# Attention by pairs of heads and 1024 queries, with part of the output projection, norms and router beside it

## The chip, the cores and the metric

The kernel runs on one core of one Trainium2 chip. The metric is the device time of one execution in microseconds, the median of several runs. Beside it stands one profiled execution, from which all rows of the trace come.

## What is computed

A block of a transformer in float32 on x of shape (2, 2048, 256): attention with 16 heads of 16 dimensions, then a mixture of 8 experts (the best 2 of each token) beside one shared expert.

```python
x = x + _layernorm(attn(_layernorm(x)))
x = x + _layernorm(ffn(_layernorm(x)))

def attn(x):                                   # B=2, S=2048, C=256, H=16, Dh=16
    qkv = (x @ w_qkv).reshape(B, S, 3, H, Dh)
    q, k, v = ...                              # each (B, H, S, Dh)
    q = _layernorm(q, q_gamma, q_beta)
    k = _layernorm(k, k_gamma, k_beta)
    att = softmax(einsum('bhsd,bhtd->bhst', q, k) / sqrt(Dh))
    return (att @ v as (B, S, C)) @ w_proj

def ffn(x):                                    # E=8, K=2, hidden 512
    shared_out = (silu(xf @ sw1) * (xf @ sw3)) @ sw2
    rw, sel = top_k(xf @ router_w.T + experts_bias, K)
    cw = softmax(rw), spread over the experts
    moe_out = sum over e of cw[e] * (silu(xf @ w1[e]) * (xf @ w3[e])) @ w2[e]
    return moe_out + shared_out
```

## The kernel before

`build` runs four stages one after the other: `project_first` (norm, q, k, v of the first batch element), `attention`, `project_and_route`, `experts`. A second path for inputs with large logits is skipped with these inputs. Each stage is a block: all engines meet before the next begins. Within a stage every engine runs its own program, written by `pipelined`: a list of stages with lags over rounds and steps; engines meet only at semaphores. There is no planner; the order is the order of the code.

`attention` has 16 rounds of 64 steps (`STEPS`). A round takes two heads, 32 steps (`GS`) each; I call 32 steps a unit. A step is one block of 128 keys against 1024 queries (`c` picks which half of the 2048): TensorE writes scores into one of three PSUM tiles `sc` (L668), ScalarE takes the exponential of 128x1024 into `pr` (L769), and four steps later (`LAG`) TensorE multiplies by V, every second step for two at once (L684), into four groups of 32 rows of `acc`. A unit's last values therefore come in step 3 of the next unit. After that VectorE copies `acc` (L785), TensorE turns it (L701), and VectorE keeps it in `O` (L793).

SyncE loads each unit into one of two buffers (`load`, `load_halves`): eight Q transfers (L556) and eight K transfers (L557) of 16 rows each, since the array's rows hold four copies of the 16 dimensions in high and low halves, and one V transfer (L636). All count on `loaded[s]`, and the first scores of a unit wait for all 17. A load waits on `pv_done`, that is until the unit before last in its buffer has had its last values. In the first eight rounds the projection of the second batch element runs beside the attention: TensorE works at fixed steps of the round (10, 14 to 34, 43 and 47; L718, L728, L739, L754) into the PSUM tile `side`, VectorE takes it from there (L805 to L858), and SyncE stores the result (L644, L647). SyncE's order in a round is load unit 0, load unit 1, the stores, so the load of the next round's unit 0 stands behind the stores, which wait for the work of steps 43 to 48.

`project_and_route` handles 32 tiles of 128 tokens in 8 groups of four: divide by the softmax's sums (L1615, L1620), turn (L1485, L1538), project (L1496), norm (L1631 to L1554), residual on GpSimd (L1577), norm again (L1659), store to `XN` (L1591), turn (L1507, L1564) and router scores `z` (L1518, L1668). SyncE first issues the eighteen transfers of W1 and W3 (L1586). `experts` begins with 16 tiles for the shared expert, then the routed ones.

Of the kernel before, what the change touches and what calls it, by code (L numbers as in the profile page):

```python
# [11 lines left out]
ALU = mybir.AluOpType  # L12
# [42 lines left out]
def pipelined(eng, stop, steps, stages, peel=0, start=0, drain=True):  # L55
# [17 lines left out]
    if drain:  # L73
        for s in range(max(lag for lag, _ in stages)):
            for lag, stage in stages:
                if s < lag:
                    stage(stop + (s - lag) // steps, (s - lag) % steps)
# [466 lines left out]
HALF_LOADS = 16  # L544


def load_halves(sp, dr, bh, Q, K, loaded):


    b, h = bh // H, bh % H  # L550
    qv = dr["QT"].rearrange("(i h d) (b c j n) -> h b i j d c n", h=H, d=DH, b=B, c=HALVES, j=2)
    kv = dr["KT"].rearrange("(i h d) (b n) -> h b i d n", h=H, d=DH, n=S)
    for j in range(2):
        for u in range(4):
            rows = slice(j * SIDE + u * DH, j * SIDE + (u + 1) * DH)
            sp.dma_start(Q[rows, :].rearrange("p (c n) -> p c n", c=HALVES), qv[h, b, u % 2, j]).then_inc(loaded, 16)  # L556
            sp.dma_start(K[rows, :], kv[h, b, u // 2]).then_inc(loaded, 16)  # L557


def attention(nc, dr, sb):  # L560
# [9 lines left out]
    with ExitStack() as ctx:  # L570
# [5 lines left out]
        Q = [sbuf(f"Q{i}", [P, HALVES * QC], F16) for i in range(2)]  # L576
        K = [sbuf(f"K{i}", [P, S], F16) for i in range(2)]
        V32 = [sbuf(f"V32_{i}", [P, KT, VZ], F32) for i in range(2)]
# [12 lines left out]
        V2 = sbuf("V2", [P, H, G1, VZ], F32)  # L591
        sc = [ctx.enter_context(nc.psum_tensor(f"sc{i}", [P, 2 * QC], F32)) for i in range(SCORES)]
# [22 lines left out]
        stored2 = sem("stored2")  # L615
        ROUNDS = B * H // 2
# [5 lines left out]
        TURN = LAG + 4  # L622
        X_AT, QK_AT, V_AT, TQ_AT = 10, ((14, 18), (22, 26)), (30, 34), (43, 47)
# [3 lines left out]
        def _(sp):  # L627
            def load(r, s):

                wait(sp, pv_done, r * PV + (s - 1) * KT)  # L630
                if isinstance(r, int) and r == FIRST_ROUNDS and s == 0:
                    sp.wait_ge(stored2, 48 * FIRST_ROUNDS)
                bh = 2 * r + s
                load_halves(sp, dr, bh, Q[s], K[s], loaded[s])
                b, h = bh // H, bh % H
                sp.dma_start(V32[s][:].rearrange("p (g t) w -> p g (t w)", t=G1),  # L636
                             dr["VF"].rearrange("p (b g) h w -> p b h g w", b=B)[:, b, h]).then_inc(loaded[s], 16)
# [18 lines left out]

        @block.tensor
        def _(pe):
            def scores(r, s):
                n = r * STEPS + s  # L660
                head, k, c = s // GS, s % GS // HALVES, s % HALVES
                if s % GS == 0:
                    pe.wait_ge(loaded[head], 16 * (HALF_LOADS + 1) * (r + 1))

                wait(pe, exp_done, n - SC_BACK[s] + 1)
                for j in range(2):
                    rows = slice(j * SIDE, (j + 1) * SIDE)
                    ins = pe.matmul(sc[SC[s]][:, j * QC:(j + 1) * QC], K[head][rows, k * P:(k + 1) * P],  # L668
                                    Q[head][rows, c * QC:(c + 1) * QC], start=True, stop=True)
                ins.then_inc(scores_ready, 1)  # L670

            def values(r, s):
# [3 lines left out]
                head, k = s // GS, s % GS // HALVES  # L676
                if k == 0:

                    wait(pe, acc_out, r * GR + head)
                pe.wait_ge(exp_done, n + 1)  # L680
                for c in range(HALVES):
                    for j in range(2):
                        i = 2 * c + j
                        ins = pe.matmul(acc[i * VZ:(i + 1) * VZ, :], V32[head][:, k, :],  # L684
# [4 lines left out]
            def turn(r, s, beside):  # L689
# [6 lines left out]
                if beside and s == GS - 1:  # L696
                    pe.wait_ge(part_taken, PARTS * r + 4)
                elif beside:
                    pe.wait_ge(part_taken, PARTS * (r + 1))
# [4 lines left out]
            def turn_beside(r, s):  # L704
                turn(r, s, True)

            def turn_alone(r, s):
                turn(r, s, isinstance(r, int) and r < FIRST_ROUNDS)
# [35 lines left out]
            def turn_qk(r, s):  # L744
                for h in range(2):
                    if s == TQ_AT[h]:
# [5 lines left out]
                        for m in range(KD):  # L752
                            for t in range(G1):
# [4 lines left out]
            pipelined(pe, FIRST_ROUNDS, STEPS, [(0, scores), (LAG, values), (TURN, turn_beside), (0, turn_x),  # L758
                                                (0, project_qk), (0, project_v), (0, turn_qk)], peel=1, drain=False)
            pipelined(pe, ROUNDS, STEPS, [(0, scores), (LAG, values), (TURN, turn_alone)], start=FIRST_ROUNDS, peel=1)  # L760
# [14 lines left out]
        def _(v):  # L775
            ordinary = v.value_load(sb["ordinary"][0:1, 0:1], min_val=0, max_val=1)
            second_stats(v, Link(v, stats2_link), sb)
# [81 lines left out]

            heads = [(LAG + 1, take), (TURN + 1, keep)]  # L860
            pipelined(v, FIRST_ROUNDS, STEPS, heads + [(0, norm_x), (0, take_x), (0, take_qk), (0, normalise),
                                                       (0, take_v), (0, split_qk)], peel=1, drain=False)
            pipelined(v, ROUNDS, STEPS, heads, start=FIRST_ROUNDS, peel=1)
# [422 lines left out]
def general_attention(nc, dr, sb, sems):  # L1286
# [6 lines left out]
    with ExitStack() as ctx:  # L1293
# [95 lines left out]
        def _(v):  # L1389
            for i in range(2):  # L1390
                v.memset(K[i][PAIR:CROWS, :], 1.0).then_inc(ones, 1)
            out = sb["O"][:, HALVES:].rearrange("p (r g c) j q d -> p r g c j q d", r=ROUNDS, g=GR)
# [9 lines left out]
            def keep(r, s):  # L1402
# [4 lines left out]
                for c in range(HALVES):  # L1407
                    ins = v.tensor_copy(
                        out[:, r, s // GS, c].rearrange("p j q d -> p q j d"),
# [15 lines left out]
def project_and_route(nc, dr, sb):  # L1425


    with ExitStack() as ctx:
# [38 lines left out]
        rw_turned = sem("rw_turned")  # L1467
        rw_ready = sem("rw_ready")
        w_in = sem("w13_in")
# [3 lines left out]
        ROUNDS, STEPS3 = GROUPS // 2, 2  # L1473
# [3 lines left out]
        def _(pe):  # L1477
# [44 lines left out]

            for k in range(KD):
                ins = pe.transpose(Z[:, k, :], sb["rw"][:, k * P:(k + 1) * P], sb["ident"][0:E, 0:E])
            ins.then_inc(rw_turned, 1)
            pe.wait_ge(rw_ready, 1)
            pipelined(pe, ROUNDS, STEPS3, [(3, turn_xn(0)), (0, turn_att), (3, turn_xn(1)), (0, project),
                                           (3, route)], peel=3)

        @block.scalar  # L1530
        def _(act):
# [855 lines left out]
```

## Times and profile before

| what | us |
|---|---|
| median of three runs (1843.19 to 1845.02) | 1844.91 |
| the profiled execution | 1846.56 |
| its span, first to last instruction | 1844.8 |
| `project_first`, 0 to about 88 | 88 |
| `attention`, about 88 to 1080.6 | 993 |
| `project_and_route`, 1080.6 to 1195.9 | 115 |
| `experts`, 1196.1 to 1844.8 | 649 |

Over the span TensorE is busy 1680.7 us (91%), ScalarE 1218.8 (66%), VectorE 518.2 (28%), GpSimd 208.1 (11%). A share of the whole span averages stages with different limits; it has to be read by stretches. In a timeline row the numbers are the start and the time covered in us, then engine, line, operation, output and inputs, the count of merged instructions, and in brackets how long the engine was idle before and what released it. SPq is SyncE's queue of DMA issues.

### The profile page before, as it was taken

To read this page: it belongs to the slowest core of one execution; us is meant where nothing else is said; L and a number is where in the kernel's file an instruction comes from. 1 tells how busy PE (TensorE), PEld (TensorE's weight loads), DVE (VectorE), ACT (ScalarE), POOL (GpSimd) and SP (SyncE) were. 2 spreads that over 40 slices of the span, in tenths; PEclk is the share of its full clock that TensorE was granted. 3 is DMA by queue.
4 is the path that set the end of the run, shared out by engine and by line. 5 is a ranking of instruction groups with operands and counts; after the bars stand their busy time and mean duration, and the time that the engine had idled before them with its cause. 6 is when DMAs were issued, how large, how long until landed. Compare 5 with 4: busy or idle time off the path is not lost. (4 is left out here: it accounts for less than half of the span.)

```text
span 1844.8 us, 30963 instructions
## 1 busy us (share of the span) xinstructions
PE 1680.7 (91%) x9530; PEld 698.9 (38%) x9531; DVE 518.2 (28%) x1464; ACT 1218.8 (66%) x1511; POOL 208.1 (11%) x354
## 2 busy tenths in 40 slices
PE   6679999999999999999999977699999999999994
PEld 4412222222222112121221236556666666666652
DVE  6631232222122000000000038555111111111388
ACT  3579999999999999999999953233222222222341
POOL 2100000000000000000000002211222222221373
PEclk9889999999999999999999987699999999999997
DMA  4412112211221211011111051141111111111353
GB/s 161 144 41 70 47 34 57 68 45 34 57 63 37 53 32 46 23 46 27 41 34 34 23 203 48 57 144 41 46 45 45 45 45 45 45 44 47 91 159 114
DMA packets 119014, 114.54 MB, mean 62 GB/s; under 512 B 47912, under 2 KB 102448, under 8 KB 118960
## 3 DMA queue, kind: packets, MB, share of 16 engines
q1 hardware_dynamic: 110560, 91.29, 16.7%
q0 software_dynamic: 7824, 22.55, 4.2%
q8 instruction: 27, 0.44, 0.1%
q14 instruction: 27, 0.22, 0.0%
q10 hardware_dynamic: 576, 0.03, 0.0%
HBM read 77.12 MB, written 36.70 MB: 62 GB/s over the span
## 5 line engine op out<-in xcount | busy, mean ns | idle before, releaser
L769 ACT ACTIVATE pr<-sc 128x1024 f32<-128x1024 f32 x1024 | 952.8, 1155 | 34.1 <-PE sc L668 32.8
L684 PE MATMUL acc<-pr,V 128*32 128x512 f32 x4096 | 546.4, 606 | 7.0 <-DVE acc_sb L785 6.2
L668 PE MATMUL sc<-Q,K 64*128 64x512 f16 x2048 | 366.3, 386 | 69.1 <-DMA V<-VF 24.5
L668 PEld LDWEIGHTS sc<-Q,K 64*128 64x128 f16 x2048 | 87.2, 93 | 576.7 <-ACT pr L769 520.9
L1991 PE MATMUL Y<-W,hT 128*128 (+1 forms) x832 | 198.7, 382 | 1.6 <-DVE O L2090 1.1
L1967 PE MATMUL GP<-W,xsT 128*128 (+1 forms) x416 | 197.6, 598 | 0.0
L1971 PE MATMUL UP<-W,xsT 128*128 (+1 forms) x416 | 195.9, 593 | 0.0
L785 DVE COPY acc_sb<-acc 128x512 f32<-128x512 f32 x32 | 22.1, 692 | 530.8 <-PE acc L684 530.8
L2043 ACT ACTIVATE hT<-HT 128x512 f32<-128x512 f32 x104 | 62.1, 597 | 164.0 <-PE HT L1980 164.0
L1991 PEld LDWEIGHTS Y<-W,hT 128*128 128x128 f32 x832 | 151.1, 192 | 19.4 <-issue 2.9
L2075 DVE TENSOR_TENSOR h<-h,UP 128x512 f32<-128x512 f32 x104 | 71.5, 687 | 278.2 <-PE UP L1971 278.1
L2037 ACT ACTIVATE h<-GP 128x512 f32<-128x512 f32 x104 | 62.1, 597 | 131.8 <-PE GP L1967 131.7
L684 PEld LDWEIGHTS acc<-pr,V 128*32 128x32 f32 x4096 | 80.8, 108 | 158.9 <-issue 112.6
L1577 POOL TENSOR_TENSOR x<-x,y 128x1024 f32 x8 | 19.7, 2463 | 1071.4 <-ACT y L1554 1071.4
L2030 ACT ACTIVATE xsT<-XT 128x256 f32<-128x256 f32 x104 | 39.8, 383 | 140.9 <-PE XT L1948 140.9
L1971 PEld LDWEIGHTS UP<-W,xsT 128*128 128x128 f32 x416 | 79.4, 191 | 100.3 <-issue 100.3
L1967 PEld LDWEIGHTS GP<-W,xsT 128*128 128x128 f32 x416 | 71.5, 192 | 50.5 <-issue 50.3
L1980 PEld LDWEIGHTS HT<-ident,h 128*128 128x128 f32 x416 | 51.9, 141 | 59.5 <-issue 53.3
L1907 POOL DMA_INDIRECT xs<-XN,unit_ids x72 | 70.9, 984 | 23.0 <-issue 22.7
L2084 DVE COPY ys<-Y 128x256 f32<-128x256 f32 x88 | 37.4, 425 | 124.0 <-PE Y L1991 123.9
L1980 PE MATMUL HT<-ident,h 128*128 128x128 f32 x416 | 62.9, 274 | 4.1 <-DVE h L2075 4.1
L1924 POOL DMA_INDIRECT O<-YS,rows x64 | 64.0, 1001 | 18.7 <-issue 17.5
(225 smaller groups left out, 1029.8 us busy)
## 6 DMA issues: line engine op xcount, KB each, us to landing
K<-KT SPq DMA_DIRECT2D x256, 64.0 KB, 2.1
YS<-ys SPq DMA_DIRECT2D x88, 128.0 KB, 1.7
VF<-V SPq DMA_DIRECT2D x16, 512.0 KB, 2.7
Q<-QT SPq DMA_DIRECT2D x256, 32.0 KB, 1.9
V<-VF SPq DMA_DIRECT2D x32, 256.0 KB, 2.9
W<-in_L_ffn_w SPq DMA_DIRECT2D x16, 512.0 KB, 11.0
KT<-HL SPq DMA_DIRECT2D x16, 256.0 KB, 2.6
QT<-HL SPq DMA_DIRECT2D x16, 256.0 KB, 2.6
```

Of the source, the lines that this page charges most:

```text
L668: ins = pe.matmul(sc[SC[s]][:, j * QC:(j + 1) * QC], K[head][rows, k * P:(k + 1) * P], Q[head][rows, c * QC:(c + 1) * QC], start=True, sto ...
L684: ins = pe.matmul(acc[i * VZ:(i + 1) * VZ, :], V32[head][:, k, :], pr[(s - HALVES + 1 + c) % NP][:, j * QC:(j + 1) * QC], start=(k == 0), ...
L769: nc.scalar.activation(pr[s % NP][:], sc[SC[s]][:], ACT.Exp, scale=LOGIT).then_inc(exp_done, 1)
L1907: pool.indirect_dma_start(out=xs[s][:], out_offset=None, in_=dr["XN"], in_offset=bass.IndirectOffsetOnAxis(ap=unit_ids[s][:], axis=0)).the ...
L1924: pool.indirect_dma_start(out=got[kind][:, j, t, :], out_offset=None, in_=dr["YS"], in_offset=bass.IndirectOffsetOnAxis(ap=rows[kind][:, j ...
L1967: ins = pe.matmul(GP[s % 2][:], xsT[s % 2][:, k, :], W1[:, e, k, :], start=(k == 0), stop=(k == KD - 1))
L1971: ins = pe.matmul(UP[s % 2][:], xsT[s % 2][:, k, :], W3[:, e, k, :], start=(k == 0), stop=(k == KD - 1))
L1980: ins = pe.transpose(HT[:, m, :], h[s % 2][:, m * P:(m + 1) * P], sb["ident"][:])
L1991: ins = pe.matmul(Y[:], hT[s % 2][:, m, :], W2[:, e, m, :], start=(m == 0), stop=(m == KH - 1))
L2037: nc.scalar.activation(h[s % 2][:], GP[s % 2][:], ACT.Silu).then_inc(silu_done, 1)
L2043: nc.scalar.activation(hT[s % 2][:], HT[:], ACT.Copy).then_inc(hT_ready, 1)
L2075: v.tensor_tensor(h[s % 2][:], h[s % 2][:], UP[s % 2][:], ALU.mult).then_inc(h_done, 1)
```

## The change

A unit is now a pair of heads and 1024 queries instead of one head and 2048: `c` picks the head of the pair, and units go by phases (batch element, half of the queries) and in a phase by pairs. `load_pair` loads a unit with 18 transfers: for each of the two heads four Q and four K transfers of 32 rows and one V transfer. The K of a pair is so loaded once for each half of the queries. The counts of steps, scores, exponentials and values stay.

Since a phase leaves 1024 tokens with all 16 heads done, rounds 8 to 11 carry two groups of two tiles each and rounds 12 to 15 one each, 24 of 32 tiles: TensorE turns `att` (step 12 of a unit), projects (16, 20), and in the next unit turns `xr` (step 2) and forms `z` (5), in `side`; VectorE does the division, both norms and the residual; GpSimd stores to `XN`. `project_and_route` keeps 2 of its 8 groups. The router's weights are turned at the start of `attention`. The weights' transfers go to ScalarE (ten) and GpSimd (eight), ahead of their other work in that stage, and nothing there waits for them any more; `experts` waits for the shared ones at its first matmul and for the others before the routed tiles.

```diff
-HALF_LOADS = 16
-def load_halves(sp, dr, bh, Q, K, loaded):
-    b, h = bh // H, bh % H
-    qv = dr["QT"].rearrange("(i h d) (b c j n) -> h b i j d c n", h=H, d=DH, b=B, c=HALVES, j=2)
+PHASES = B * HALVES
+LOADS_PAIR = 18
+def load_pair(sp, dr, unit, Q, K, V32, loaded):
+    phase, h = unit // (H // 2), unit % (H // 2) * 2
+    b, c = phase // HALVES, phase % HALVES
+    qv = dr["QT"].rearrange("(i h d) (b c j n) -> h b c j i d n", h=H, d=DH, b=B, c=HALVES, j=2)
     kv = dr["KT"].rearrange("(i h d) (b n) -> h b i d n", h=H, d=DH, n=S)
-    for j in range(2):
-        for u in range(4):
-            rows = slice(j * SIDE + u * DH, j * SIDE + (u + 1) * DH)
-            sp.dma_start(Q[rows, :].rearrange("p (c n) -> p c n", c=HALVES), qv[h, b, u % 2, j]).then_inc(loaded, 16)
-            sp.dma_start(K[rows, :], kv[h, b, u // 2]).then_inc(loaded, 16)
+    for e in range(2):
+        for j in range(2):
+            for u in range(2):
+                rows = slice(j * SIDE + u * 2 * DH, j * SIDE + (u + 1) * 2 * DH)
+                sp.dma_start(Q[rows, e, :], qv[h + e, b, c, j]).then_inc(loaded, 16)
+                sp.dma_start(K[rows, e, :], kv[h + e, b, u].unsqueeze(0).to_broadcast([2, DH, S])).then_inc(loaded, 16)
+        sp.dma_start(V32[:, e].rearrange("p (g t) w -> p g (t w)", t=G1),
+                     dr["VF"].rearrange("p (b g) h w -> p b h g w", b=B)[:, b, h + e]).then_inc(loaded, 16)
...
+        ATT_AT, PROJ_AT, XR_AT, Z_AT = 12, (16, 20), 2, 5
...
-                    ins = pe.matmul(sc[SC[s]][:, j * QC:(j + 1) * QC], K[head][rows, k * P:(k + 1) * P],
-                                    Q[head][rows, c * QC:(c + 1) * QC], start=True, stop=True)
+                    ins = pe.matmul(sc[SC[s]][:, j * QC:(j + 1) * QC], K[unit][rows, c, k * P:(k + 1) * P],
+                                    Q[unit][rows, c, :], start=True, stop=True)
...
-            pipelined(pe, ROUNDS, STEPS, [(0, scores), (LAG, values), (TURN, turn_alone)], start=FIRST_ROUNDS, peel=1)
+            pipelined(pe, PAIR_ROUNDS, STEPS, units + [(TURN, turn_routing_two), (GS, z_two), (0, att_two)],
+                      start=FIRST_ROUNDS, peel=1, drain=False)
+            pipelined(pe, ROUNDS, STEPS, units + [(TURN, turn_routing_one), (GS, z_one), (0, att_one)],
+                      start=PAIR_ROUNDS, peel=1)
...
-        ROUNDS, STEPS3 = GROUPS // 2, 2
+        ROUNDS, STEPS3 = 1, 2
+        DONE = GROUPS - ROUNDS * STEPS3
...
         def _(act):
+            for name, dst in (("w1", "W1"), ("w3", "W3")):
+                act.dma_start(sb[dst][:, E], dr["s" + name][0].rearrange("(k p) n -> p k n", p=P)
+                              ).then_inc(w13_shared, 16)
+            for e in range(E // 2):
+                for name, dst in (("w1", "W1"), ("w3", "W3")):
+                    act.dma_start(sb[dst][:, e], dr[name][e].rearrange("(k p) n -> p k n", p=P)).then_inc(w13_in, 16)
```

SyncE, the loads of the first unit. The rows name the tile written, the tensor read and the shape written. Before, the end of the first unit's load and the start of the second's:

```order
L556 DMA Q0<-QT 16x2x512
L557 DMA K0<-KT 16x2048
L636 DMA V32_0<-VF 128x8x64
L556 DMA Q1<-QT 16x2x512
L557 DMA K1<-KT 16x2048
```

Now, the end of the first head's part and the start of the second's, into the same buffers:

```order
L560 DMA Q0<-QT 32x1x512
L561 DMA K0<-KT 32x1x2048
L562 DMA V32_0<-VF 128x8x64
L560 DMA Q0<-QT 32x1x512
L561 DMA K0<-KT 32x1x2048
```

The transfers are as many as before but one, write 32 rows instead of 16, and V comes twice in a unit.

TensorE, the passage from one unit to the next in the second half of the attention (`xr` is the normed residual of a routed group, `acc_sb` the copy of `acc`). Before:

```order
L668 MATMUL sc<-Q,K 128x512 x4
L684 MATMUL acc<-pr,V_1 32x512 x4
L701 MATMUL side<-ident,acc_sb 128x128 x4
L668 MATMUL sc<-Q,K 128x512 x4
L684 MATMUL acc<-pr,V_1 32x512 x4
```

Now:

```order
L710 MATMUL sc<-Q,K 128x512 x2
L789 MATMUL side<-ident,xr 128x128 x4
L710 MATMUL sc<-Q,K 128x512 x2
L726 MATMUL acc<-pr,V_1 32x512 x4
L710 MATMUL sc<-Q,K 128x512 x4
L726 MATMUL acc<-pr,V_0 32x512 x4
L796 MATMUL side<-rwT,xrT 128x8 x4
L710 MATMUL sc<-Q,K 128x512 x4
L726 MATMUL acc<-pr,V_0 32x512 x4
L739 MATMUL side<-ident,acc_sb 128x128 x4
```

Two pieces of routed work, the turns of `xr` and the scores `z`, stand ahead of the turn of `acc_sb`; the other two, on `att`, stand later in the unit.

ScalarE at the start of `project_and_route`. Before:

```order
L1538 ACTIVATE attT<-TA 128x2x2x128 x4
L1545 ACT_TABLE_LOAD
L1545 ACTIVATE root<-ve 128x4
L1554 ACTIVATE y<-Y,away,rs 128x256 x4
L1538 ACTIVATE attT<-TA 128x2x2x128 x2
```

Now:

```order
L1726 DMA W<-in_L_ffn_sw 128x2x512 x2
L1730 DMA W<-in_L_ffn_w 128x2x512 x8
L1738 ACTIVATE attT<-TA 128x2x2x128 x4
L1745 ACT_TABLE_LOAD
L1745 ACTIVATE root<-ve 128x4
```

Ten issues stand ahead of the first copy of `attT`.

## Rows read from the trace of the kernel before

**Rows 1.** busy time of each engine in stretches; the columns stand in the first line

```profile
core 0: us, PE busy (x) PEld busy (x) DVE busy (x) ACT busy (x) POOL busy (x), PEclk, DMA share, GB/s
88.00:101.00 13.00, 0.21 (x2) 0.13 (x4) 9.50 (x47) 1.28 (x1) 0.00 (x0) 0.50 0.39 103
350.00:400.00 50.00, 48.19 (x336) 11.93 (x332) 14.31 (x31) 47.50 (x52) 0.00 (x0) 1.00 0.14 39
700.00:750.00 50.00, 46.41 (x338) 10.12 (x334) 1.57 (x3) 49.95 (x56) 0.00 (x0) 1.00 0.14 38
1150.00:1200.00 50.00, 31.51 (x154) 26.82 (x153) 28.05 (x152) 12.66 (x29) 10.76 (x8) 0.63 0.17 56
```

**Rows 2.** timeline, DVE, first half of the attention: start, us, instruction, idle before and releaser

```profile
201.22 0.69 DVE L785 COPY acc_sb<-acc 128x512 f32<-128x512 f32 x1 [0.65 <-PE acc L684]
...
231.10 0.69 DVE L785 COPY acc_sb<-acc 128x512 f32<-128x512 f32 x1 [16.61 <-PE acc L684]
...
264.44 0.69 DVE L785 COPY acc_sb<-acc 128x512 f32<-128x512 f32 x1 [0.66 <-PE acc L684]
```

**Rows 3.** the same, second half of the attention

```profile
814.46 0.69 DVE L785 COPY acc_sb<-acc 128x512 f32<-128x512 f32 x1 [24.43 <-PE acc L684]
...
873.37 0.69 DVE L785 COPY acc_sb<-acc 128x512 f32<-128x512 f32 x1 [24.43 <-PE acc L684]
```

**Rows 4.** timeline, all engines, around the border of two rounds of the first half

```profile
216.32 0.35 SPq L556 DMA_DIRECT2D Q<-QT  x1
...
224.89 0.40 SPq L636 DMA_DIRECT2D V<-VF  x1
...
227.90 0.61 PE L668 MATMUL sc<-Q,K 64*128 64x512 f16 x4 [0.60 <-DMA V<-VF]
```

**Rows 5.** page, its DMA issues: tile, queue, count, KB each, median us to landing

```profile
K<-KT SPq DMA_DIRECT2D x256, 64.0 KB, 2.1
...
Q<-QT SPq DMA_DIRECT2D x256, 32.0 KB, 1.9
V<-VF SPq DMA_DIRECT2D x32, 256.0 KB, 2.9
```

**Rows 6.** GB/s in 40 slices of 1080 to 1110 us, transfers of 2 KB rows

```profile
GB/s 0 0 66 366 396 412 279 298 385 352 401 385 399 404 407 401 393 382 385 393 385 393 382 388 382 385 385 393 388 385 385 385 388 385 388 208 85 307 348 66
```

**Rows 7.** GB/s in 40 slices of 0 to 40 us, transfers of 1 KB rows

```profile
GB/s 0 8 109 89 220 355 368 222 258 356 370 367 354 349 346 347 350 349 331 111 24 15 0 0 0 0 0 29 406 90 0 0 0 221 303 0 0 0 16 0
```

**Rows 8.** timeline, PE, what the moved work is made of

```profile
847.60 0.66 PE L701 MATMUL side<-ident,acc_sb 128*128 128x128 f32 x4
...
1130.60 1.92 PE L1518 MATMUL Z<-rwT,xnT 128*128 128x8 f32 x16 [1.34 <-DVE z L1668]
...
1205.82 1.88 PE L1967 MATMUL GP<-W,xsT 128*128 128x512 f32 x4
1207.54 1.88 PE L1971 MATMUL UP<-W,xsT 128*128 128x512 f32 x4
```

**Rows 9.** timeline, project_and_route

```profile
1080.61 0.92 SPq L1586 DMA_DIRECT2D W<-in_L_ffn_sw  x2
...
1084.32 0.60 ACT L1538 ACTIVATE attT<-TA 128x512 f32<-128x512 f32 x1 [7.41 <-PE TA L1485]
...
1098.96 2.34 POOL L1577 TENSOR_TENSOR x<-x,y 128x1024 f32 x1 [1013.36 <-ACT y L1554]
...
1105.48 1.38 DVE L1659 TENSOR_SCALAR xn<-x,mv,rs 128x256 f32<-128x256 f32 x4
1106.59 2.48 POOL L1577 TENSOR_TENSOR x<-x,y 128x1024 f32 x1 [5.29 <-ACT y L1554]
...
1188.34 1.09 PE L1507 MATMUL TX<-ident,xn 128*128 128x128 f32 x4
...
1195.66 0.19 DVE L1668 TENSOR_TENSOR z<-Z,rbias 128x32 f32<-128x32 f32 x1 [6.95 <-PE Z L1518]
```

**Rows 10.** line L1586: issues of the weights, ns min/median/max

```profile
L1586 SPq DMA_DIRECT2D W<-in_L_ffn_w x16: 463/1019/2397, 1081.6 to 1097.4; - x16
```

More of the change, by code:

```diff
@@ L75, in pipelined @@
             for lag, stage in stages:
-                if s < lag:
+                if s < lag and stop + (s - lag) // steps >= 0:
                     stage(stop + (s - lag) // steps, (s - lag) % steps)
@@ L683, in values @@
                         i = 2 * c + j
-                        ins = pe.matmul(acc[i * VZ:(i + 1) * VZ, :], V32[head][:, k, :],
+                        ins = pe.matmul(acc[i * VZ:(i + 1) * VZ, :], V32[unit][:, c, k, :],
                                         pr[(s - HALVES + 1 + c) % NP][:, j * QC:(j + 1) * QC],
@@ L687, in values, with turn @@
                 ins.then_inc(pv_done, 1)
-            def turn(r, s, beside):
+            def turn(r, s):
                 if s % GS != GS - 1:
@@ L695, in turn @@
                 wait(pe, out_done, g)
[L696 to L699, printed above, removed]
                 for q in range(QC // P):
@@ new lines, in turn_routing_one, with project_att @@
+            def turn_routing_one(r, s):
+                if isinstance(r, int) and r < PAIR_ROUNDS:
+                    return turn_routing_two(r, s)
+                if s % GS == GS - 1:
+                    pe.wait_ge(route_taken, EACH * (r + 9 - PAIR_ROUNDS))
+                turn(r, s)
+            def project_att(g, unit, s):
+                if s == ATT_AT:
+                    pe.wait_ge(att2_ready, g + 1)
+                    pe.wait_ge(out_done, unit)
+                    for t in range(2):
+                        for k in range(KD):
+                            ins = pe.transpose(side_x[:, k, t * P:(t + 1) * P], att[:, t, k * P:(k + 1) * P],
+                                               sb["ident"][:])
+                    ins.then_inc(route_psum, 1)
+                for t in range(2):
+                    if s == PROJ_AT[t]:
+                        if t == 0:
+                            pe.wait_ge(route_taken, EACH * g + 1)
+                        for k in range(KD):
+                            ins = pe.matmul(side_v[:, t, :], attT[:, k, t * P:(t + 1) * P], sb["wproj"][:, k, :],
+                                            start=(k == 0), stop=(k == KD - 1))
+                        if t == 1:
+                            ins.then_inc(route_psum, 1)
@@ new lines, in project_z @@
+            def project_z(g, s):
+                if s == XR_AT:
+                    pe.wait_ge(xr_ready, g + 1)
+                    pe.wait_ge(route_taken, EACH * g + 2)
+                    for t in range(2):
+                        for k in range(KD):
+                            ins = pe.transpose(side_x[:, k, t * P:(t + 1) * P], xr[:, t, k * P:(k + 1) * P],
+                                               sb["ident"][:])
+                    ins.then_inc(route_psum, 1)
+                if s == Z_AT:
+                    pe.wait_ge(route_taken, EACH * g + 3)
+                    for t in range(2):
+                        for k in range(KD):
+                            ins = pe.matmul(side[:, t * E:(t + 1) * E], xrT[:, k, t * P:(t + 1) * P],
+                                            sb["rwT"][:, k, :], start=(k == 0), stop=(k == KD - 1))
+                    ins.then_inc(route_psum, 1)
@@ new lines, in route_z @@
+            def route_z(g, unit, f, j, q, s):
+                if s == XR_AT + 1:
+                    v.wait_ge(route_psum, EACH * g + 3)
+                    v.tensor_copy(xrT[:], side_x).then_inc(route_taken, 1)
+                if s == Z_AT + 1:
+                    v.wait_ge(route_psum, EACH * g + 4)
+                    v.tensor_tensor(z6[:, f, j, q], side[:, 0:2 * E].rearrange("p (t e) -> p t e", e=E),
+                                    sb["rbias"][:].unsqueeze(1).to_broadcast([P, 2, E]),
+                                    ALU.add).then_inc(route_taken, 1)
@@ L860, in _, with att_one, z_one @@
+            def att_one(r, s):
+                one(route_att, r, s)
+            def z_one(r, s):
+                if isinstance(r, int) and r < PAIR_ROUNDS:
+                    return z_two(r, s)
+                one(route_z, r, s)
             heads = [(LAG + 1, take), (TURN + 1, keep)]
```

207 lines of the change are left out of this document (159 added, 48 removed).

## The prediction

> **What bounds the kernel now.** I read the stretches first. In the second half of the attention ScalarE is busy 49.95 of 50 us and TensorE 46.4; in the first half, where the second batch's projection runs beside it, TensorE has 48.2 and ScalarE drops to 47.5. So the exponentials set the pace of the second half and TensorE joins them in the first [rows 1]. The copies of `acc` come once per 32 steps (a unit): 231.10 minus 201.22 and 264.44 minus 231.10 make a first-half round of 63.2 us [rows 2]; 814.46 to 873.37 is a second-half round of 58.9, 29.45 a unit [rows 3]. Then come 115 us of `project_and_route` (1080.6 to 1195.9) [rows 9], in which TensorE is busy 31.5 of 50 us at a granted clock of 0.63 [rows 1]; after that the experts, which the change leaves alone.
>
> The third thing to read is the border of two rounds. SyncE loads a unit's Q, K and V with 17 transfers. In the first half it may only start them when the round's stores are out: the first Q goes at 216.32, the V at 224.89, and TensorE starts the next round at 227.90 after waiting 0.60 us for that V [rows 4]. So a load that takes 11.6 us from first issue to landing has no room there at all. In the second half it has the whole unit, from the release of its buffer about 3.2 us into the unit before (227.90 to 231.10) to that unit's end: 29.45 - 3.2 = 26 us [rows 2 to 4].
>
> **The change, part by part.**
>
> *`project_and_route`, 8 groups of four tiles down to 2.* The chain of two groups is already in the trace: the second group's residual is at 1106.59 + 2.48 = 1109.07. Statistics and norm took the first group from 1101.30 to 1106.86, 5.6 us, so 1114.6. From the last group's first turn to its last z is 1188.34 to 1195.85, 7.5 us, so the end is at 1122.1 instead of 1195.9: -73.7 us [rows 9]. Against it, ScalarE now issues ten weight transfers ahead of its first copy, which it starts at 1084.32 today [rows 9]. SyncE's issues took 0.46 us at best and 1.02 in the median [rows 9, 10]; ten of them end 4.6 to 10.2 us after 1080.6, so the copy is late by 1 to 6.5; I take 3.5, near the short end because the first two took 0.92 together. GpSimd's eight issues delay only a residual that comes 18 us later. Sum: **-70 us** (-67 to -73). The weights still land long before the experts.
>
> *The routed work beside the attention.* One group of two tiles costs TensorE 8 transposes (0.6 us for four), 8 matmul instructions of 256 columns (0.43 us for 512, so 0.215) and 8 small ones for z (1.92 us for sixteen): 1.2 + 1.7 + 1.0 = 3.9 us [rows 8]. The first half carries 3 x 0.6 + 8 x 0.43 + 8 x 0.215 = 7.0 us of such work in a round and is 63.2 - 58.9 = 4.3 us longer [rows 2, 3], 0.61 us lost for each one added. Four rounds with two groups (7.8 us) would lose 4.8 each, four with one group 0 to 2.4, say 1.5: **+25 us** (15 to 34), if the exponentials still set the pace. VectorE, busy 1.6 of 50 us there [rows 1], and GpSimd's stores have room. Where a unit waits for its load anyway this work lies inside that wait.
>
> *The loads.* This is the term that decides. A unit now needs both heads' K, each written for 32 partitions by one transfer, so 8 transfers of 128 KB instead of 8 of 64 KB; 8 Q transfers of 32 KB as before; and 2 V of 256 KB instead of one. What is new besides bytes is their form. Each Q and K transfer took 16 rows from the source and wrote 16; V and every weight 128 and 128. Now the source of Q is 2 x 16 rows (`i d n`) and the source of K 2 copies of 16 rows, against 32 rows in SBUF: the outermost count of the source is 2. No row of this trace has such a transfer, so I bound it.
> Lower bound: it spreads over the 16 DMA engines as before. K lands after 2.1 us, Q 1.9, V 2.9 [rows 5], the issues stay near 0.46 us, one issue more. Then the first load and the eight tight borders lose some 3 us in all.
> Upper bound: the outermost count limits the engines, 2 of 16. Full speed is 388 GB/s with 2 KB rows (412 at its peak) [rows 6] and 350 with 1 KB rows [rows 7], so two engines give 48.5 and 43.8 GB/s: K 2.7 us each (2.55 at the peak), Q 0.75, and V, still on all, 1.0 (its landing minus Q's) [rows 5]. All of these share the same two engines, so they add: 8 x 2.7 + 8 x 0.75 + 2 x 1.0 = 29.6 us and 1.9 for a landing; K's longer rows speak for the peak rate, which gives 30.3. I take L = **31 us** per unit (29 to 33).
> I take the upper bound. The rows cannot tell the two ends apart, but in each of them source and destination have the same outermost count, 16 or a multiple, so none shows a transfer that had to be cut anew and yet ran wide.
> [...]
>
> With L = 31 the attention is bound by its loads:
> - First load: 31 us from 88.0 instead of about 12.8 (TensorE starts 0.2 us before 101.0) [rows 1]: +18.
> - First half, per round. The load of unit 1 is released 3.2 us into unit 0; TensorE restarts after a long wait at a granted clock near 0.5, as it does after the first load [rows 1], some 2 us slower to there. So unit 1 starts 3.2 + 2 + 31 = 36.2 us after unit 0. The next round's load goes 18.3 us after unit 1 starts (216.32 minus 198.0, where 198.0 is 201.22 - 3.2) [rows 2, 4], so the next round starts 18.3 + 31 = 49.3 later. 85.5 instead of 63.2 [rows 2]: +22.3, eight times **+178**.
> - Second half: a unit every 3.2 + 31 = 34.2 us instead of 29.45, 15 times: **+71** (here the wait is only 3 us a unit, so I charge no slow restart; with it up to 30 more). The routed work (2.4 us a unit at most) hides in it: 0.
> Sum: 18 + 178 + 71 - 70 = **+197 us**. The profiled execution took 1846.6 (span 1844.8) and would take 2043; the median of the runs is 1844.9, which makes **2042**.
>
> **The rivals.**
> 1. The loads stay wide. For it: bytes alone are harmless, the DMA share is 0.14 in both halves [rows 1]. Then 1844.9 - 70 + 25 + 3 = **1803**, faster. It decides as soon as L stays under about 12 us in the first half and 26 in the second.
> 2. Only the repeated K is narrow and Q wide: L = 31 - 6 = 25. The round's borders then cost 18.3 + 25 + 36 - 63.2 = 16 us, eight times 128, the second half is free of it and pays 25, the first load 12: 1844.9 - 70 + 128 + 25 + 12 = **1940**.
> 3. Both ends wrong about the moved work: the loads are wide, but the side work holds up `acc`'s copy on VectorE or lengthens steps by more than 70 us. It would have to cost over 1.5 us for each us of added TensorE work where the first half shows 0.61; I give it hardly anything: about 1850.
>
> **How the numbers follow.** Case L = 31 has 0.82 and its own range is 1965 to 2130: one us of L is worth 8 x 2 + 15 + 1 = 32 us, so 29 to 33 alone makes 1978 to 2106; slow restarts and the weight issues add the rest. Rival 1 has 0.14, rival 2 0.03, rival 3 0.01. The range 1965 to 2130 leaves out about two in ten. A measurement of this kernel tells about 0.2% (3.7 us) from no change: faster 0.14, same 0.01, slower 0.85.
>
> **What would show it.** Right: K's transfers land many us after their issue, TensorE waits for the last V at the start of nearly every unit, copies of `acc` in the second half stand 34 us apart, the DMA share is low in spite of the waits, `project_and_route` takes about 45 us. Wrong: K lands after 2 to 3 us and TensorE waits for ScalarE as before; then it is rival 1, rounds 8 to 11 take about 63.7 us and 12 to 15 about 60.4.

## The result

| what | us |
|---|---|
| before, median of four runs (1843.19 to 1845.29) | 1844.97 |
| changed kernel, median of four runs (2115.47 to 2117.53) | 2115.48 |
| ratio, 95% interval | 1.147 (1.1453 to 1.1488) |
| forecast and its range | 2042 (1965 to 2130) |

The changed kernel is 270.5 us slower. The direction and the cause were forecast; the time is 73 us beyond the forecast, inside the range.

The page of the changed kernel: TensorE's granted clock in 40 slices of the span, the mean busy share of the DMA engines in tenths, and the groups of scores and exponentials (busy us, mean ns, idle us before them and what ended most of it).

```profile
PEclk9678979879888897998998989986999999999997
DMA  4311111111111111111111111125211111111253
...
L882 ACT ACTIVATE pr<-sc 128x1024 f32<-128x1024 f32 x1024 | 965.5, 1062 | 353.2 <-PE sc L710 352.4
L710 PE MATMUL sc<-Q,K 64*128 64x512 f16 x2048 | 368.7, 404 | 303.6 <-DMA V<-VF 275.5
```

ScalarE waits 353 us for scores, and TensorE 275.5 us for loads. The list of waits of the changed kernel says how often (total us, times, longest):

```profile
PE sc L710 <- DMA V<-VF: 275.5, 31, 30.9
```

That is once for nearly every one of the 32 units. The DMA engines meanwhile are about a tenth busy: slow loads on idle engines. The timeline of the changed kernel at one border of rounds in the first half and at one unit of the second (the form of [rows 4]):

```profile
259.05 0.71 SPq L560 DMA_DIRECT2D Q<-QT  x1
...
266.04 3.27 SPq L560 DMA_DIRECT2D Q<-QT  x1
...
277.99 0.40 SPq L562 DMA_DIRECT2D V<-VF  x1
...
290.23 1.04 PE L710 MATMUL sc<-Q,K 64*128 64x512 f16 x4 [20.38 <-DMA V<-VF]
```

```profile
1307.15 0.68 SPq L560 DMA_DIRECT2D Q<-QT  x1
...
1326.25 1.11 SPq L562 DMA_DIRECT2D V<-VF  x1
...
1338.34 1.03 PE L710 MATMUL sc<-Q,K 64*128 64x512 f16 x4 [4.47 <-DMA V<-VF]
```

From the first Q to the first scores it is 290.23 - 259.05 = 31.2 us and 1338.34 - 1307.15 = 31.2 us: L, the length of a unit's load, was 31.2 where I took 31. In [rows 4] the same distance is 11.6. The last V goes out 18.9 and 19.1 us after the first Q, so some 12 us of each load pass after its last issue. Single issues now block for 3 us and more (6.5 at most); why is not shown. What flows in such a stretch shows in the busy times of stretches (us of each engine, then granted clock, DMA share, GB/s), changed kernel:

```profile
core 0: us, PE busy (x) PEld busy (x) DVE busy (x) ACT busy (x) POOL busy (x), PEclk, DMA share, GB/s
283.00:290.00 7.00, 0.00 (x0) 0.00 (x0) 0.00 (x0) 0.00 (x0) 0.00 (x0) 0.50 0.12 46
290.00:295.50 5.50, 5.28 (x24) 0.67 (x24) 0.00 (x0) 3.56 (x4) 0.00 (x0) 0.50 0.00 0
1338.00:1343.80 5.80, 5.46 (x26) 0.73 (x28) 0.00 (x0) 3.75 (x4) 0.00 (x0) 0.53 0.00 0
```

Between 283 and 290 nothing but the load is under way, TensorE stands still for it, and the DMA share is 0.12: 0.12 x 16 = 1.9 engines, which move 46 GB/s; I had estimated 43.8 to 48.5 for two engines from [rows 6, 7]. A share alone could also be sixteen slow engines. The DMA packets of the trace tell the two apart: between 283 and 289 us exactly two packets are in flight for 91% of the time and never more than four. The next two rows are the starts of units, at half the clock. I come back to them.

The copies of `acc` [rows 2, 3] divide the difference up: from the first to the 17th copy it is the eight rounds of the first half, from there to the last the second half. The first, 17th and 32nd of the changed kernel:

```profile
157.99 0.69 DVE L900 COPY acc_sb<-acc 128x512 f32<-128x512 f32 x1 [0.66 <-PE acc L726]
...
857.40 0.69 DVE L900 COPY acc_sb<-acc 128x512 f32<-128x512 f32 x1 [0.66 <-PE acc L726]
...
1410.53 0.69 DVE L900 COPY acc_sb<-acc 128x512 f32<-128x512 f32 x1 [23.25 <-PE acc L726]
```

| part, us | before | changed | difference | forecast |
|---|---|---|---|---|
| start to the first copy | 138.45 | 157.99 | +19.5 | +18 |
| first to 17th copy | 499.2 | 699.4 | +200.2 | +178 |
| 17th to 32nd copy | 440.7 | 553.1 | +112.5 | +71 |
| `project_and_route` | 115.3 | 52.4 | -62.9 | -70 |
| sum | | | +269.3 | +197 |

The spans differ by 2113.9 - 1844.8 = 269.1. The experts take the same time in both.

### The profile page after: what moved, and what is told of

The parts are those of the page before. It is cut to its first block and busy times, and to the rows that moved or that the text cites. A ratio compares the mean times of both kernels' runs of the same rounds, so it can differ in the third digit from the quotient of the medians.

```text
span 2113.9 us, 31802 instructions
## 1 busy us (share of the span) xinstructions
PE 1705.7 (81%) x9530; PEld 686.4 (32%) x9531; DVE 596.3 (28%) x1806; ACT 1204.9 (57%) x1451; POOL 207.7 (10%) x368
## 5 line engine op out<-in xcount | busy, mean ns | idle before, releaser
L882 ACT ACTIVATE pr<-sc 128x1024 f32<-128x1024 f32 x1024 | 965.5, 1062 | 353.2 <-PE sc L710 352.4
L710 PE MATMUL sc<-Q,K 64*128 64x512 f16 x2048 | 368.7, 404 | 303.6 <-DMA V<-VF 275.5
L726 PE MATMUL acc<-pr,V 128*32 128x512 f32 x4096 | 572.8, 633 | 9.7 <-DVE acc_sb L900 9.6
L710 PEld LDWEIGHTS sc<-Q,K 64*128 64x128 f16 x2048 | 80.7, 94 | 800.0 <-ACT pr L882 459.2
L685 POOL DMA_DIRECT2D XN<-xr x12 | 8.9, 746 | 1277.6 <-issue 763.7
## 6 DMA issues: line engine op xcount, KB each, us to landing
W<-in_L_ffn_w POOLq DMA_DIRECT2D x16, 512.0 KB, 10.5
```

The lines of the kernel that those rows point to most:

```text
L710: ins = pe.matmul(sc[SC[s]][:, j * QC:(j + 1) * QC], K[unit][rows, c, k * P:(k + 1) * P], Q[unit][rows, c, :], start=True, stop=True)
L726: ins = pe.matmul(acc[i * VZ:(i + 1) * VZ, :], V32[unit][:, c, k, :], pr[(s - HALVES + 1 + c) % NP][:, j * QC:(j + 1) * QC], start=(k == 0 ...
L882: nc.scalar.activation(pr[s % NP][:], sc[SC[s]][:], ACT.Exp, scale=LOGIT).then_inc(exp_done, 1)
```

## The experiments

Each begins where the one before it left a question. All times are medians where several runs are given.

**1. Sixteen outermost in the sources of Q and K.** The rows of SBUF are permuted the same way in Q and K, (dimension, copy) instead of (copy, dimension), so that the outermost count of each source is 16 instead of 2 against the 32 rows written; the scores are the same sums. Bytes, transfers, tiles and all other work stay.

```diff
-    qv = dr["QT"].rearrange("(i h d) (b c j n) -> h b c j i d n", h=H, d=DH, b=B, c=HALVES, j=2)
+    qv = dr["QT"].rearrange("(i h d) (b c j n) -> h b c j d i n", h=H, d=DH, b=B, c=HALVES, j=2)
-  sp.dma_start(K[rows, e, :], kv[h + e, b, u].unsqueeze(0).to_broadcast([2, DH, S]))
+  sp.dma_start(K[rows, e, :], kv[h + e, b, u].unsqueeze(1).to_broadcast([DH, 2, S]))
```

> The changed kernel with one thing altered: the 32 rows of a Q or K transfer are taken in the order (dimension, copy) instead of (copy, dimension), in Q and K alike, so the scores stay the same. Bytes, rows, row lengths and the count of transfers stay; only the outermost count of the source goes from 2 to 16. If that count limits the width, the load of a unit falls from about 33 us (the units of the second half stand 36.9 us apart) to what the issues allow: sixteen issues at the 0.62 us of the changed kernel and two of V make 11, plus 2.9 for V to land, 14 us. That is hidden in the second half and some 2.5 us late at eight borders: 1803 + 20 = about 1820 us, K landing after 2 to 3 us. Rival (the doubled bytes, or two copies read from the same rows, make the load slow): nothing changes, about 2100 us.

Measured: 1857.77 us against 1845.67 for the kernel before, ratio 1.0062 (1.0038 to 1.0087). An order of two indices gives back 258 of the 270 us. The page's DMA issues now state landings (KB each, median us), and the border of the second and third rounds reads:

```profile
K<-KT SPq DMA_DIRECT2D x256, 128.0 KB, 2.7
V<-VF SPq DMA_DIRECT2D x64, 256.0 KB, 3.1
...
Q<-QT SPq DMA_DIRECT2D x256, 32.0 KB, 2.3
```

```profile
224.03 0.64 SPq L560 DMA_DIRECT2D Q<-QT  x1
...
236.79 0.45 SPq L562 DMA_DIRECT2D V<-VF  x1
...
239.93 1.03 PE L710 MATMUL sc<-Q,K 64*128 64x512 f16 x4 [5.12 <-DMA V<-VF]
```

And the stretch from the first issue to the last, in the columns of stretches:

```profile
224.00:237.00 13.00, 9.26 (x68) 1.74 (x60) 0.00 (x0) 11.20 (x13) 0.00 (x0) 0.97 0.49 131
```

The DMA share is 0.49 with 131 GB/s where the changed kernel had 0.12 and 46, and ten or more packets are in flight for some 40% of the stretch. So the form of the transfer, not its bytes, was the cause. The first form has two packets at a time, 1.9 engines' worth of share; this one up to sixteen and more.

But my wide case stood at 1803, and this is 55 us more; it is 38 more than the 1820 expected of this run. The load is 15.9 us (224.03 to 239.93), not 11.6: most issues take 0.56 to 0.64 us each with gaps, so that the last goes out 12.8 us after the first, against 8.6 in [rows 4]. There is no room for it at the border, and after the wait of 5.12 us TensorE takes 244.60 - 239.93 = 4.7 us to the copy of `acc`, not 3.2: 4.3 + 1.5 = 5.8 of the 6.2 us that a round takes longer than before.

**2 and 3. One of the two narrow at a time.** Experiment 2 puts K back to copies outermost and leaves Q with sixteen; experiment 3 does the reverse. Since the rows of Q and K then no longer match, both compute other scores; the amount of work is unchanged. One run each.

Experiment 2:

```diff
-  sp.dma_start(K[rows, e, :], kv[h + e, b, u].unsqueeze(1).to_broadcast([DH, 2, S]))
+  sp.dma_start(K[rows, e, :], kv[h + e, b, u].unsqueeze(0).to_broadcast([2, DH, S]))
```

Experiment 3:

```diff
-    qv = dr["QT"].rearrange("(i h d) (b c j n) -> h b c j d i n", h=H, d=DH, b=B, c=HALVES, j=2)
+    qv = dr["QT"].rearrange("(i h d) (b c j n) -> h b c j i d n", h=H, d=DH, b=B, c=HALVES, j=2)
```

> As the changed kernel, but only Q's rows are reordered so that its source has 16 outermost; K keeps its 2. Q and K then no longer meet row by row, so the attention multiplies mismatched dimensions; the work is the same. By the width, only K is slow: a unit's load loses the 6 us of Q and takes about 27, so second-half units stand about 31 us apart instead of 36.9, a first-half round takes about 77 us instead of 88, and the time is about 1930 to 1970 us. Rival (the repeated source of K has nothing to do with it, Q's halves that lie far apart do): about 1820 us.

> As the changed kernel, but only K's rows are reordered (16 outermost), Q keeps its 2; the attention again multiplies mismatched dimensions. By the width: Q's transfers take 8 x 0.75 = 6 us on their two engines, less than the 11 us of the issues, so the load takes about 14 us and the time is that of both reordered, about 1820 us, within 10. Rival (K's doubled bytes are what is slow): above 2050 us.

Measured: 1965.8 and 1873.05 us. With only K narrow the load is 276.15 - 249.57 = 26.6 us; with both it was 31.2. SyncE's packets in flight show the width of each tensor apart (Q's are of 1 KB, K's of 4 KB), in a stretch of each second half: the most at once, and the share of the time with any in flight in which there are at most two.

| kernel, stretch in us | Q: most, share | K: most, share |
|---|---|---|
| before, 700 to 1050 | 17, 30% | 16, 22% |
| changed, 900 to 1350 | 4, 96% | 4, 97% |
| experiment 1, 720 to 1080 | 17, 34% | 20, 20% |
| experiment 2, 850 to 1150 | 16, 41% | 4, 96% |
| experiment 3, 720 to 1080 | 4, 92% | 19, 24% |

So each tensor's width follows its own source. The timeline of experiment 2:

```profile
249.57 0.66 SPq L560 DMA_DIRECT2D Q<-QT  x1
...
276.15 1.04 PE L710 MATMUL sc<-Q,K 64*128 64x512 f16 x4 [15.80 <-DMA V<-VF]
```

In experiment 2 the second half is free again: rounds with two groups of routed work take 63.4 us there, the same as in experiment 1, since 26.6 us of load plus a start fit into a unit. Rival 2 had forecast L = 25 and 1940 for this form; measured are 26.6 and 1965.8, the lines of its sum each a few us short, the borders most (128 forecast, 140 measured). Experiment 3 missed its expectation as a time (about 1820), since it inherits experiment 1's borders; over experiment 1 it is 15 us. Its issues of Q take 0.67 us instead of 0.56, and its last V goes out 13.4 us after the first Q at such a border, where it was 12.2 to 12.8. So the narrow Q costs little alone, the narrow K 108 us, both together 258. The costs don't add, because a load costs nothing until it is longer than its window, and the windows differ: from 26.6 to 31.2 us of load the first half loses 60 us more, and the second half, where 26.6 still fitted, 87.

**4. The repeated K alone, in the kernel before.** K's two transfers of 16 rows become one of 32 rows from two copies; twelve transfers of Q and K a unit instead of sixteen, nothing else of the change.

```diff
-HALF_LOADS = 16
+HALF_LOADS = 12
...
-            sp.dma_start(K[rows, :], kv[h, b, u // 2]).then_inc(loaded, 16)
+            if u % 2 == 0:
+                both = slice(j * SIDE + u * DH, j * SIDE + (u + 2) * DH)
+                sp.dma_start(K[both, :], kv[h, b, u // 2].unsqueeze(0).to_broadcast([2, DH, S])).then_inc(loaded, 16)
```

> The kernel before with one part of the change: the two K transfers of 16 rows that read the same source become one of 32 rows with a source of 2 copies of 16. Bytes are the same, 12 transfers of Q and K instead of 16. By the width, K's four transfers take 4 x 2.7 = 10.8 us on two engines, so a load takes about 14.5 us instead of 11.6 and each of the eight borders of the first half comes about 3 us late: 1845 + 20 to 25 = about 1867 us; the second half keeps its 58.9 us a round. Rival (width does not depend on the outermost count): four issues fewer, the border's waits go, 1843 us.

Measured: 1892.34 us against 1845.67, ratio 1.0248 (1.0222 to 1.0273). The form of the transfer does its harm without any other part of the change. I had expected 1867. Its border:

```profile
223.96 0.36 SPq L556 DMA_DIRECT2D Q<-QT  x1
...
238.67 1.04 PE L670 MATMUL sc<-Q,K 64*128 64x512 f16 x4 [3.70 <-DMA V<-VF]
239.63 1.93 PE L686 MATMUL acc<-pr,V 128*32 128x512 f32 x8
...
244.16 0.69 DVE L787 COPY acc_sb<-acc 128x512 f32<-128x512 f32 x1 [22.00 <-PE acc L686]
```

The load is 14.7 us instead of 11.6, 3.1 a border. Most of the miss is in the next rows: from the first scores to the copy of `acc` it is 244.16 - 238.67 = 5.5 us, against 231.10 - 227.90 = 3.2 in [rows 2, 4], since four scores take 1.04 us instead of 0.61 and eight values 1.93 instead of 1.07, at a granted clock of 0.55 in these 5.5 us against 1.00 in the 3.2. The wait of 3.70 us so costs its own length and 2.3 us more; the 5.12 us in experiment 1 cost 1.5 more, at a clock of 0.65 in the 4.7 us after them.

**5. The next load ahead of the stores.** To experiment 1, one digit in SyncE's order for the first half: the load of the next round's first unit goes ahead of this round's stores.

```diff
-            pipelined(sp, FIRST_ROUNDS, 2, [(0, load), (0, store)], peel=1)
+            pipelined(sp, FIRST_ROUNDS, 2, [(0, load), (1, store)], peel=1)
```

> The kernel with sixteen outermost in both sources, and one change more: in SyncE's program the load of the next round's first unit stands ahead of the stores of this round's projection instead of behind them. Theory (in the eight first rounds the missing time is the load at the border of two rounds: with sixteen outermost a round is 69.1 us, where half of it without the border, twice, is 62.8, so 6.3 us per border, because the first Q is issued only after the stores and the last V is issued 12.8 us later): seven borders move, 7 x 6.3 = 44 us, so 1857.8 - 44 = 1814 us, and rounds of about 62.8 us. Rival (the rounds are longer because the loads' transfers delay the exchange of the projection through the same queues, or because TensorE is slower there, and not because of the place in the order): 1850 to 1858 us.

Measured: 1816.99 us, ratio 0.9848 (0.983 to 0.9865) to the kernel before (1844.02 in this comparison). 41 us less than experiment 1, where 44 were expected; rounds of the first half are 62.8 us (copies of `acc`):

```profile
203.40 0.69 DVE L900 COPY acc_sb<-acc 128x512 f32<-128x512 f32 x1 [0.65 <-PE acc L726]
...
266.17 0.69 DVE L900 COPY acc_sb<-acc 128x512 f32<-128x512 f32 x1 [0.66 <-PE acc L726]
...
646.13 0.69 DVE L900 COPY acc_sb<-acc 128x512 f32<-128x512 f32 x1 [0.66 <-PE acc L726]
...
709.57 0.69 DVE L900 COPY acc_sb<-acc 128x512 f32<-128x512 f32 x1 [0.74 <-PE acc L726]
...
960.61 0.69 DVE L900 COPY acc_sb<-acc 128x512 f32<-128x512 f32 x1 [0.74 <-PE acc L726]
...
1021.43 0.69 DVE L900 COPY acc_sb<-acc 128x512 f32<-128x512 f32 x1 [0.75 <-PE acc L726]
```

Only the eighth border stays late, by 6.4 us (579.97 to 615.90 is 35.9 us where the others have 29.5): there the second batch's load has to wait for the last store.

**6. The same order in the kernel before.** Is experiment 5's gain one of the order alone?

```diff
-            pipelined(sp, FIRST_ROUNDS, 2, [(0, load), (0, store)], peel=1)
+            pipelined(sp, FIRST_ROUNDS, 2, [(0, load), (1, store)], peel=1)
```

> The kernel before, with only SyncE's order changed: the next round's first load ahead of the stores. Tells what of a gain of the new order belongs to the order alone. Before, the border shows the first scores waiting 0.6 us for V in the row read, so the order should be worth little: 7 borders of 0.6 us and at most 1.5, so 1835 to 1842 us against 1845. Rival (the border of the kernel before hides more than the one row shows, the unit after it being longer for another reason): down to 1825.

Measured: 1843.13 us against 1844.02, ratio 0.9994 (0.9983 to 1.0005): no difference, and just above the 1835 to 1842 expected. Its round is 261.31 - 198.55 = 62.8 us, which is also what most rounds of the kernel before take (264.44 to 327.20); the 63.2 of [rows 2], on which I built, was a longer one near the start. The load of 11.6 us just fits. So 5's gain repairs a loss that the longer load had made.

**7. The weights' issues.** To experiment 5, the ten weight transfers of `project_and_route` are issued by SyncE instead of ScalarE.

```diff
         def _(act):
-            for name, dst in (("w1", "W1"), ("w3", "W3")):
-                act.dma_start(sb[dst][:, E], ...).then_inc(w13_shared, 16)
-            for e in range(E // 2):
-                for name, dst in (("w1", "W1"), ("w3", "W3")):
-                    act.dma_start(sb[dst][:, e], ...).then_inc(w13_in, 16)
         def _(sp):
+            for name, dst in (("w1", "W1"), ("w3", "W3")):
+                sp.dma_start(sb[dst][:, E], ...).then_inc(w13_shared, 16)
+            for e in range(E // 2):
+                for name, dst in (("w1", "W1"), ("w3", "W3")):
+                    sp.dma_start(sb[dst][:, e], ...).then_inc(w13_in, 16)
```

> The kernel of the run before it (sixteen outermost, load ahead of stores) with ScalarE's ten weight transfers of project_and_route issued by SyncE instead, ahead of its stores of that stage; GpSimd keeps its eight. Theory (in the changed kernel the first copy of the turned attention comes 14 us after the stage's begin, since ScalarE is held by the ten issues, against 3.7 us before): 10 us less than the run before it, so about 1804 us. Rival (the first copies wait for something else at the stage's begin, or the weights' traffic holds TensorE's operands up): within 3 us of the run before it.

Measured: 1807.06 us, ratio 0.9787 (0.9764 to 0.981) to the kernel before; 9.9 us less than experiment 5, where 10 were expected. The start of the stage in the changed kernel, then in experiment 7:

```profile
1412.87 0.91 ACTq L1726 DMA_DIRECT2D W<-in_L_ffn_sw  x2
1413.82 13.22 ACTq L1730 DMA_DIRECT2D W<-in_L_ffn_w  x8
...
1427.09 1.08 ACT L1738 ACTIVATE attT<-TA 128x512 f32<-128x512 f32 x2 [17.95 <-issue]
```

```profile
1113.31 0.90 SPq L1780 DMA_DIRECT2D W<-in_L_ffn_sw  x2
...
1114.25 13.95 SPq L1784 DMA_DIRECT2D W<-in_L_ffn_w  x8
1116.58 0.60 ACT L1731 ACTIVATE attT<-TA 128x512 f32<-128x512 f32 x1 [6.99 <-PE TA L1683]
```

The first copy comes 14.2 us after the stage's first issue when ScalarE issues, 3.3 us when SyncE does, 3.7 in [rows 9]. The eight transfers hold their engine for 13 to 14 us on either; SyncE has nothing to do in that time. The DMA engines are full meanwhile: from 1420 to 1427 us of the changed kernel they move 393 GB/s at a share of 1.02, while no compute engine works. This is the fastest kernel here that computes the whole result, 37 us below the kernel before.

**8. Without the routed work.** To experiment 5, the turns, projection, norms and router scores of rounds 8 to 15 are left out, so this kernel doesn't compute them for 24 of the 32 tiles, and zeros go on instead.

```diff
-            pipelined(pe, PAIR_ROUNDS, STEPS, units + [(TURN, turn_routing_two), (GS, z_two), (0, att_two)],
+            pipelined(pe, PAIR_ROUNDS, STEPS, units + [(TURN, turn_routing_two)],
...
-            pipelined(v, PAIR_ROUNDS, STEPS, heads + [(GS, z_two), (0, att_two)], start=FIRST_ROUNDS, peel=1,
+            pipelined(v, PAIR_ROUNDS, STEPS, heads, start=FIRST_ROUNDS, peel=1,
...
```

> The kernel with sixteen outermost and the load ahead of the stores, without the routed work in rounds 8 to 15 (the turn of attention, the projection, the turn of the normed residual, the router's scores, VectorE's division and norms of 24 of 32 tiles); the tiles that they would give are zero, so this kernel leaves that part of the computation out. Its time measures what the routed work costs in the second half when the loads don't bind. Theory of the prediction's wide case (TensorE is the limit there, and two-group rounds take 63.7 and one-group rounds 60.4 against 58.9): 25 us less than the kernel with it, so about 1789 us, and rounds of 58.9 us throughout. Rival (ScalarE is the limit and the routed work is beside it): within 5 us, 1809 to 1814.

Measured: 1794.65 us, 22.3 less than experiment 5, where 25 were expected. The copies of `acc` in its second half:

```profile
647.01 0.69 DVE L898 COPY acc_sb<-acc 128x512 f32<-128x512 f32 x1 [24.36 <-PE acc L726]
...
706.00 0.69 DVE L898 COPY acc_sb<-acc 128x512 f32<-128x512 f32 x1 [24.43 <-PE acc L726]
```

59.0 us against experiment 5's 709.57 - 646.13 = 63.4 with two groups and 1021.43 - 960.61 = 60.8 with one. Without the routed work ScalarE is busy in 58.95 of the 59 us from 647 and TensorE in 54.8; with it, in 59.6 and 61.0 of the 63 us from 647. So the rival, ScalarE as the limit and the routed work free beside it, is out: the added work makes ScalarE wait. That it does so through TensorE is read from these busy times; the run takes TensorE's and VectorE's part away together. From the 17th copy to the last, experiment 8 takes 440.6 us, the kernel before 440.7, experiment 5 465.0: the routed work costs 24.3 us beside the attention.

## Why the prediction was right, step by step

The direction, the cause and the length of a load came out as forecast. The forecast was still 73 us short, all four parts of its sum missed the same way, and none hid another. What was right and what was short, in the prediction's order:

- **The border as the place that reads first.** Right, and it decided nearly every experiment: 11.6 us of load fit [rows 4], 14.7 cost 47 us, 15.9 cost 49, 26.6 cost 140, 31.2 cost 200 (first to 17th copy against the kernel before).
- **Two engines, L = 31.** Right: 31.2 twice, 1.9 engines' share, 46 GB/s. That Q and K share the two engines held too: of their packets together at most two are in flight for 95% of 259 to 290 us, and never more than four. But the reason that I gave for the upper bound does not hold as I put it. I had argued that no row shows a transfer with unequal counts that ran wide. Experiment 1 has unequal counts, 16 in the source against 32 rows written, and ran wide (a DMA share of 0.49, 131 GB/s); in experiments 1 to 3 the 32 rows written stay, and a tensor is narrow where its source has 2 outermost (four packets at once at most) and wide where it has 16 (16 to 20). That the outermost count limits the engines was an assumption of mine: no row of the kernel before showed it. V, which I kept on all engines, reaches 21 packets of 256 B at once in the changed kernel. That the load is 25 us with K alone narrow held nearly: 26.6.
- **First load +18.** 19.5.
- **First half +178, measured +200.** The structure held, and three sizes were each a little off. Unit 1's first scores, then the next round's, then its unit 1's come at 239.29, 290.23 and 327.61. From unit 1 to the next round I had 18.3 + 31 = 49.3, and it was 50.9, because the load goes 259.05 - 239.29 = 19.8 us after unit 1's start, not 18.3. From unit 0 to unit 1 I had 36.2, and it was 37.4, of which 6.0 pass until the load's first issue (296.23), not 5.2. And most rounds before took 62.8, not my 63.2.

The rows are TensorE's and SyncE's timeline of the changed kernel:

```profile
239.29 0.61 PE L710 MATMUL sc<-Q,K 64*128 64x512 f16 x4 [2.01 <-DMA V<-VF]
...
296.23 0.67 SPq L560 DMA_DIRECT2D Q<-QT  x1
...
327.61 0.61 PE L710 MATMUL sc<-Q,K 64*128 64x512 f16 x4 [2.88 <-DMA V<-VF]
328.15 1.06 PE L726 MATMUL acc<-pr,V 128*32 128x512 f32 x8
```

- **Second half +71, measured +112.** The mis-sized term is the one that I charged nothing for: "here the wait is only 3 us a unit, so I charge no slow restart". A unit takes 37.4 us. Its load goes out 0.4 us after the copy of `acc` of the unit before (1306.79, 1307.15), takes 31.2, and then from the first scores to the next copy it is 1343.89 - 1338.34 = 5.6 us, not 3.2. The stretch 1338.0 to 1343.8 above has a granted clock of 0.53, with 0.50 from 1338 to 1343, after 4.47 us of waiting that followed a 1 us wait. Of the 3.2 us that a unit is over the forecast 2.4 are this slow restart and 0.4 the way from the copy to the first issue. Over 14 units the restart alone is 33 us; I had written "with it up to 30 more" and left it out of the sum. 14 such units are 45 us over in all, and the last unit, whose load was early, is short. That the slow restart is the cause is read from the clock and from the instructions' durations; no run removes it alone.

The two copies, and between them the eight values after the wait of 4.47 us, to be held against the 1.06 us of 328.15 above, after one of 2.88:

```profile
1306.79 0.69 DVE L900 COPY acc_sb<-acc 128x512 f32<-128x512 f32 x1 [1.23 <-PE acc L726]
...
1339.31 1.93 PE L726 MATMUL acc<-pr,V 128*32 128x512 f32 x8
...
1343.89 0.69 DVE L900 COPY acc_sb<-acc 128x512 f32<-128x512 f32 x1 [31.49 <-PE acc L726]
```

- **The routed work, 0 inside the wait and +25 if the loads are wide.** The second was measured: 22.3 us by the medians, 24.3 by the copies. The first-half rate of 0.61 us lost for each us added carried over nearly: two-group rounds take 63.4 (forecast 63.7), 4.4 us for the 7.8 estimated, which is 0.57, far from the 1.5 that rival 3 needed; one-group rounds take 60.8 (60.4). In the changed kernel itself the 0 inside the waits is not measured apart.
- **`project_and_route` -70, measured -63.** The 73.7 us of chain came about: in experiment 7, where ScalarE copies on time, 694.2 us lie between the last copy of `acc` (1110.97) and the end of the span (1805.2); before it was 1844.8 - 1078.3 = 766.5, so 72.3 more. The mis-sized term is ScalarE's ten issues: I took 3.5 us, bounded by 6.5, and they cost 10.5 (14.2 instead of 3.7 to the first copy). Both ends came from SyncE's issues in [rows 9, 10], 0.46 to 1.02 us each, and I went near the best two. Here two queues feed DMA engines that are full (393 GB/s, above), and ScalarE's eight take 1.65 us each, beyond the dear end.
- **Rival 1, wide loads, 1803.** It was refuted, as forecast, but its price was wrong too: with wide loads, experiment 1 took 1858. I had "the issues stay near 0.46 us". They take 0.56 to 0.64 with gaps, and with one transfer more that makes a wide load 4.3 us longer than the one that just fitted: +49 us in the first half, the slow restarts included. With that repaired (experiment 5) it is 1817, and with the weights' issues moved (experiment 7) 1807.

What stays open: why a transfer that writes 32 rows takes longer to issue, 0.56 us with sixteen outermost and 0.62 with two, where 16 rows took 0.35 [rows 4]. Widths between 2 and 16 were not tried.

## What to carry to other kernels

When a load is cut anew, read the outermost count of both of its sides before its bytes: here one exchange of two indices in the sources, made the same way in Q and K, was worth 258 us, and the page's mean DMA share (a tenth) looked harmless throughout. Then compare the load's length, from first issue to last landing, with the window from the release of its buffer to its first use, at each kind of border apart; beyond the window each us counts (4.6 us more of load cost the second half 87 us), and where TensorE's clock fell in the wait, 1.5 to 2.4 us more. Large transfers belong on a queue whose engine has nothing urgent behind them: ten issues moved from ScalarE to SyncE were worth 9.9 us.

## What the runs showed of the hardware that I had not expected

- A wait of 4.47 us at a unit's end brought the granted clock to 0.53 for the next 5.8 us, as much as one of 20.38 us did (0.50); after a wait of 2.88 us four scores took their 0.61 us, at a clock of 1.00. In experiment 4 the restart after 3.70 us was slow too (1.04 us for four, a clock of 0.55).
- Eight weight transfers held the issuing engine for 13.2 us on ScalarE and 13.95 on SyncE, 1.65 to 1.74 us each, while GpSimd issued eight of its own. Before, SyncE issued sixteen such transfers alone in 17.05 us, 1.07 each.
- In the changed kernel single issues on SyncE took far longer than their median of 0.62 us, up to 6.5 us (at 391.82). This one came after nine issues in the 7 us before it:

```profile
1314.29 5.36 SPq L560 DMA_DIRECT2D Q<-QT  x1
```
